# A graph-attention layer on eight cores: a unit's first row behind the chunk of its slot, and table steps and adjacency loads earlier in the projection stage

## The chip, the cores and the metric

The kernel runs on the eight cores of one Trainium2 chip. Each core has its engines: TensorE (PE, matrix multiplication), VectorE (DVE), ScalarE (ACT), GpSimd (POOL) and SyncE (SP, which issues the transfers here). A core computes 1024 of the 8192 rows of the output; the cores do not talk to each other. The metric is the device time of the slowest core in microseconds.

## What is computed

```python
h = relu(layernorm(x))                       # x: 8192 x 256
hp = (h @ W.T).reshape(n, 8, 32)             # 8 heads of 32
s_src, s_dst = einsum(hp, a_src), einsum(hp, a_dst)
attn = s_src[:, None] + s_dst[None, :] + adj[..., None] * We[:, 0] + be
attn = where(adj > 0, attn, -inf)
attn = softmax(leaky_relu(attn, 0.2), axis=1)
out = x + einsum('ijh,jhd->ihd', attn, hp) + h @ Wr.T + br
```

## The kernel before

**The projection stage** walks over the 64 tiles of 128 nodes. For each tile DVE takes the mean and variance (`stat`, `aggregate`), POOL the inverse root for a whole group of tiles (`root`, L627 to L633; groups of eight from tile 8 on), ACT normalises (`normal`, L763), PE transposes (`flip_x`, L1253), ACT copies (L770), PE projects (`project`, L1280), and DVE weighs the projected rows (L989), which SP stores in batches of four tiles (`store_table`, L461). POOL's program is a list by tile: a root where its group is due, the quarters of the logits (`quarter`, L646 to L654, and `split`, L663 to L671), and between them the **table steps** of the first three units of the next stage, placed by the table `TABLE_STEPS`. A unit's tables are built in four steps from its adjacency tile: step 0 (three passes, L602, L604, L606), step 1 (L610), step 2 (L613), step 3 (L616). Each engine runs its list in order, so a root waits behind every step that stands ahead of it.

SP's queue is a list too: x in parts of four tiles (`load_x`, L413), the adjacency of units 0 and 1 (`load_raw`, L435) and of unit 2 (`third_adj`, L487), and the stores. The stores of a quarter (`store_quarter`, L466 to L473) wait for POOL's split.

**The attention stage** goes through 44 units, eleven for each block of 256 output rows; a unit has six tiles, but unit 0 and the second unit of each later block (12, 23, 34) have four. For unit u and head m, PE adds a *row* into the unit's half of PSUM (`row`, L1352, V), DVE makes the *score* from it and the tables (`score`, L1094), ACT takes the exponential (`exp`, L819), and PE later multiplies it with the table in *chunks* (`chunk`, L1378 numerators, L1375 denominators). PE's order is a list of slots: even unit u has its row of head m in slot 16·(u/2) + 2m, an odd one five slots later, so every slot has one row and one chunk of 24 passes in the trace's count. Two units are in flight. When a unit's last score is done, ACT and DVE *inject* the next unit's adjacency into the same V, ACT the first four tiles (`inject`, L813), DVE the last two (`inject_last`, L1106). The new unit's first row (m = 0) waits for both, every other row for the score before it in its unit.

Of the kernel before, what the change touches and what calls it, by code (L numbers as in the profile page):

```python
# [53 lines left out]
XPARTS = [(0, 2), (2, 4)] + [(t, t + 4) for t in range(4, T, 4)]  # L54
XFIRST = 9
ROOTS = [(0, 2), (2, 4), (4, 8)] + [(t, t + 8) for t in range(8, T, 8)]
TABLE_STEPS = {13: (0, 0), 15: (0, 1), 18: (0, 2), 20: (0, 3), 23: (1, 0), 26: (1, 1), 28: (1, 2), 31: (1, 3),
               35: (2, 0), 39: (2, 1), 41: (2, 2), 44: (2, 3)}
SEL_AT = 1
WARM = 4  # L60
STEP = 5
# [3 lines left out]
def slot(u, m):  # L65

    return 16 * (u // 2) + 2 * m + STEP * (u % 2)
# [6 lines left out]
def size_of(u):  # L74
    return SIZES[u // UB][u % UB]

def first_tile(u):
    return sum(SIZES[u // UB][:u % UB])
# [55 lines left out]
def gat_layer(nc, x, adj_t, W, We, be, a_src, a_dst, br, W_t, Wr_t, out):  # L135
    ctx = ExitStack()
    with ctx:
# [272 lines left out]
        def _(sp):  # L410
            def load_x(n):
                lo, hi = XPARTS[n]
                sp.dma_start(xs[:, lo:hi, :], x[lo * P:hi * P, :].rearrange("(t p) c -> p t c", p=P))\  # L413
                  .then_inc(x_here[n], 16)
# [7 lines left out]
            load_x(3)  # L422
            load_x(4)
            sp.dma_start(be_all[:, :], be.partition_broadcast(P)).then_inc(be_here, 16)
            for n in range(5, XFIRST):
                load_x(n)

            def load_raw(u):
                ib, first, size = u // UB, first_tile(u), size_of(u)
                if u >= 2:  # L430
                    sp.wait_ge(tables_ready, u - 1)
                    sp.wait_ge(injected, u - 1)
                    if u >= 4:
                        sp.wait_ge(last_injected, u - 3)
                sp.dma_start(raw[:, u % 2, 0:size], adj_t[first * P:(first + size) * P, ib * IB:(ib + 1) * IB]  # L435
                             .rearrange("(n p) i -> p n i", p=P)).then_inc(adj_here[u % 2], 16)
# [9 lines left out]
            def load_sel(u):  # L446
                t, s = first_tile(u), u % SEL_RING
                if u >= SEL_RING:
                    sp.wait_ge(v_ready, OP[(u - SEL_RING, H - 1)] + 1)
                for a in range(size_of(u)):  # L450
                    strip = a // 2 * HALF
                    sp.dma_start(sel[strip + NS:strip + KR, s, a % 2], col_dram[:, t + a]).then_inc(sel_here[s], 16)

            def store_rs():
                sp.wait_ge(rs_ready, OT)
                sp.dma_start(resid_dram.rearrange("(t p) c -> p t c", p=P), rs).then_inc(rs_stored, 16)

            def store_table(b):
                rows, k = slice(b * BT * P, (b + 1) * BT * P), b % HS_RING
                sp.wait_ge(weighted, BT * (b + 1))  # L460
                sp.dma_start(table_dram[rows, :].rearrange("(t p) c -> p t c", p=P), hs[k]).then_inc(hs_stored[k], 16)  # L461

            def store_quarter(g):
                tiles = slice(g * QT, (g + 1) * QT)
                sp.wait_ge(quarter_split, g + 1)
                sp.dma_start(plain_dram[g * QT * P:(g + 1) * QT * P, C:].rearrange("(t p) c -> p t c", p=P),  # L466
                             over[:, tiles, :]).then_inc(quarter_stored, 16)
                sp.dma_start(col_dram[:, tiles].rearrange("k t h j -> (t h) k j"), q_split[:, :, P:])\
                  .then_inc(quarter_stored, 16)
                if g == 0:  # L470
                    sp.dma_start(split_dram.rearrange("k t h j -> (t h) k j"), q_split[:, :, 0:P])\
                      .then_inc(quarter_stored, 16)
                    sp.dma_start(row_dram.rearrange("t h j -> (t h) j"), q_full[:, 0:P]).then_inc(quarter_stored, 16)  # L473

            for b in range(NB):
                if b == OT // BT:
                    store_rs()
                if b:
                    store_table(b - 1)
                    if XFIRST + b - 1 < len(XPARTS):  # L480
                        load_x(XFIRST + b - 1)
                if b in (1, 3):
                    load_raw(b // 2)
                if b == 6:
                    sp.wait_ge(rs_stored, 16)
                    first = first_tile(2) * P
                    sp.dma_start(third_adj.rearrange("p (n i) -> p n i", i=IB),  # L487
                                 adj_t[first:first + size_of(2) * P, 0:IB].rearrange("(n p) i -> p n i", p=P))\
                      .then_inc(third_here, 16)
                for g in range(NQ - 1):  # L490
                    if b == (g + 1) * QT // BT + 3:
                        store_quarter(g)
                first = b - QT // BT - 4
                if first == 0:
                    sp.wait_ge(quarter_stored, 64)
                    sp.wait_ge(drow_ones, 1)
                    for k in range(HS_RING):
                        sp.wait_ge(hs_stored[k], 16)
                if 0 <= first < 3:

                    for j in range(STRIPS):
                        sp.dma_start(drow[j * HALF + first * H:j * HALF + (first + 1) * H, :, :]
                                     .rearrange("h b (q j) -> h (b q) j", j=P),
                                     split_dram[first, 0:OT].rearrange("q h j -> h q j")).then_inc(drow_here, 16)
                elif 3 <= first < 3 + SEL_RING:
                    sp.wait_ge(sel_ready, 2 * (first - 2))
                    load_sel(first - 3)
                    for n in range(PAIR_RING - 4):
                        if min(PAIRS[n][0], SEL_RING - 1) == first - 3:
                            load_pair(n)  # L510
# [67 lines left out]
        def _(gp):  # L578
# [101 lines left out]
            for t in range(T):  # L680
# [5 lines left out]
                for g in range(NQ - 1):  # L686
                    if t == (g + 1) * QT:
                        quarter(g)
                    if t == (g + 1) * QT + 9:
                        split(g)  # L690
                if t in TABLE_STEPS:
                    tables(*TABLE_STEPS[t])
            quarter(NQ - 1)
# [552 lines left out]
        def _(pe):  # L1246
# [87 lines left out]
            def row(u, m):  # L1334

                s, ib, halved = u % SEL_RING, u // UB, (u, m) in HALVED
                if m == 0:
                    pe.wait_ge(injected, u + 1)
                    if u >= 2:
                        pe.wait_ge(last_injected, u - 1)  # L1340
                    pe.wait_ge(sel_here[s], 16 * sum(size_of(w) for w in range(s, u + 1, SEL_RING)))
                strips = size_of(u) // 2
                steps = [(j, r) for r in range(2) for j in range(strips)]
                for j, r in sorted(steps) if halved else steps:
                    if m and r == 0 and j == 0 and (u, m - 1) in HALVED and halved:
                        pe.wait_ge(first_scored, HALVED.index((u, m - 1)) + 1)
                    elif m and (j, r) == (0, 0):
                        pe.wait_ge(e_ready, OP[(u, m - 1)] + 1)
                    elif m and halved and (j, r) == (1, 0):
                        pe.wait_ge(e_ready, OP[(u, m - 1)] + 1)  # L1350
                    rows, a = slice(j * HALF, j * HALF + KR), 2 * j + r
                    ins = mm(V[u % 2][:, a * IB:(a + 1) * IB], sel[rows, s, r, m, :], drow[rows, ib, :],  # L1352
                             start=False, stop=False, skip_group_check=True)
                    if halved and (j, r) == (0, 1):
                        ins.then_inc(first_ready, 1)
                ins.then_inc(v_ready, 1)
# [41 lines left out]
            def chunks_until(last):  # L1398
                while todo and todo[0][0] <= last:
                    chunk(*todo.pop(0)[1:])  # L1400

            for u, m in ORDER:
                row(u, m)
                if (u, m) == (0, 1):
                    pe.wait_ge(smax_spread, 1)
                    turn_quarter(NQ - 1)
                if slot(u, m) < CHUNK_AT[0]:
                    keep_warm(WARM)
                chunks_until(slot(u, m))
                if slot(u, m) in TURNS:  # L1410
                    turn_sums(*TURNS[slot(u, m)])
                if slot(u, m) in WIPES:
                    n = WIPES[slot(u, m)]
                    pe.wait_ge(turn_read, 2 * n + 2)
                    clear([turned[n % 2]]).then_inc(turn_wiped, 1)
# [68 lines left out]
```

## Time and profile before

| what | value |
|---|---|
| time, median of 3 runs | 763.33 us (763.14 to 765.97) |
| the profiled execution | 763.78 us, slowest core's span 761.4 us |
| busy in the span | PE 717.8 us (94%), DVE 685.1 (90%), ACT 644.2 (85%), POOL 603.7 (79%) |
| chain that ended last | DVE 67%, PE 13%, issue 8%, POOL 6% |
| x parts, issue to landing | 512 KB, 9.0 us (median) |

The span is the time from a core's first to its last instruction. The chain is followed back from the last instruction to what released each step. An engine that is idle and not on the chain costs nothing.

### The profile page before, as it was taken

How to read it: one execution, taken by the hardware profiler on the slowest of the kernel's cores; microseconds unless marked ns; L12 is line 12 of the kernel's file. 1: busy time of each engine (PE TensorE's matmuls, PEld its weight loads, DVE VectorE, ACT ScalarE, POOL GpSimd, SP SyncE). 2: the span in 40 equal slices, each digit the busy share in tenths (PEclk: the TensorE clock that was granted, in tenths of full speed). 3: DMA queues.
4: the chain of work that ended last, by engine and by line, in shares of the span. 5: the costliest groups of instructions: out<-in, count | busy, mean ns of one | idle time of the engine just before them, and what ended most of it. 6: DMA issues, size and time to landing. Idle time of an engine off the chain costs nothing.

```text
span 761.4 us, 24475 instructions; the slowest of 8 cores (756.8 to 761.4 us)
## 1 busy us (share of the span) xinstructions
PE 717.8 (94%) x10763; PEld 325.4 (43%) x10763; DVE 685.1 (90%) x754; ACT 644.2 (85%) x586; POOL 603.7 (79%) x388
## 2 busy tenths in 40 slices
PE   6899877999999999899999999999999999999995
PEld 4667652343444344343344343344344433443442
DVE  4888628999999998999999989999999999999981
ACT  2467645999999998899999989999999989999980
POOL 5379944589889869899989879999988889999400
PEclk7999989999999999999999999999999999999998
DMA  5798648234343243354343343344334334334100
GB/s 160 189 272 219 178 136 214 62 116 130 93 130 128 90 124 126 98 151 123 113 128 109 102 126 123 116 130 127 105 104 130 111 109 144 115 104 131 44 19 19
DMA packets 103692, 94.27 MB, mean 124 GB/s; under 512 B 16024, under 2 KB 102808, under 8 KB 103576
## 3 DMA queue, kind: packets, MB, share of 16 engines
q1 hardware_dynamic: 102216, 91.83, 40.2%
q8 instruction: 86, 1.41, 0.8%
q10 hardware_dynamic: 1360, 0.79, 0.4%
q14 instruction: 30, 0.25, 0.1%
HBM read 81.03 MB, written 11.57 MB: 122 GB/s over the span
## 4 chain that ended last, share of the span: by engine, by line
DVE 67%; PE 13%; issue 8%; POOL 6%; ACT 3%; DMA 1%; DVEq 1%; ACTq 0%; POOLq 0%
DVE ps L1094 59%; PE den_bank L1375 4%; PE num_bank L1378 4%; DVE v L1106 3%; ACT ps L819 2%; PE v L1352 2%; PE v L1280 1%; DMA ps<-in_L_gnn_W_t_dram 1%; POOL ps L629 1%; DVE ps L901 1%; POOL tbl L613 1%; POOL tbl L616 1%; PE num_bank L1280 1%; PE den_bank L1288 1%; DVE stage L989 1%
## 5 line engine op out<-in xcount | busy, mean ns | idle before, releaser
L1094 DVE SCALAR_TENSOR_TENSOR ps<-v,tbl 128x1536 f32<-128x1536 f32 (+2 forms) x357 | 575.2, 1679 | 7.7 <-PE v L1352 6.8
L819 ACT ACTIVATE ps<-ps,shift 128x1536 f32<-128x1536 f32 (+1 forms) x352 | 533.9, 1534 | 33.7 <-DVE ps L1094 13.3
L1378 PE MATMUL num_bank<-ps,table 128*32 128x256 f32 x4096 | 257.0, 383 | 0.0
L1375 PE MATMUL den_bank<-ps,table 128*1 128x256 f32 x4096 | 252.5, 378 | 0.0
L1378 PEld LDWEIGHTS num_bank<-ps,table 128*32 128x32 f32 x4096 | 115.5, 109 | 94.7 <-issue 36.1
L1352 PE MATMUL v<-drow,sel 27*128 27x256 bf16 x2048 | 139.5, 273 | 14.5 <-ACT v L813 10.7
L616 POOL TENSOR_TENSOR tbl<-tbl,pen 128x1536 f32<-128x1536 f32 (+1 forms) x44 | 149.3, 3394 | 3.4
L613 POOL TENSOR_TENSOR tbl<-pen,raw 128x1536 f32<-128x1536 f32 (+1 forms) x43 | 146.0, 3395 | 3.4
L1375 PEld LDWEIGHTS den_bank<-ps,table 128*1 128x1 f32 x4096 | 88.6, 83 | 112.6 <-issue 36.1
L1352 PEld LDWEIGHTS v<-drow,sel 27*128 27x128 bf16 x2048 | 40.8, 92 | 164.9 <-issue 97.2
L610 POOL TENSOR_SCALAR tbl<-raw 128x1536 f32<-128x1536 f32 (+1 forms) x43 | 61.6, 1433 | 42.2 <-DVE ps L1094 40.0
L602 POOL TENSOR_SCALAR pen<-raw 128x1536 f32<-128x1536 f32 (+1 forms) x43 | 61.4, 1428 | 9.7 <-POOL tbl L616 5.9
L606 POOL TENSOR_SCALAR pen<-pen 128x1536 f32<-128x1536 f32 (+1 forms) x44 | 63.5, 1442 | 3.6
L604 POOL TENSOR_SCALAR pen<-pen 128x1536 f32<-128x1536 f32 (+1 forms) x44 | 63.2, 1435 | 3.6
L1280 PE MATMUL v<-ps 128*128 128x280 f32 x204 | 59.4, 416 | 4.6 <-DVE stage L989 4.1
L813 ACT ACTIVATE v<-raw 128x1024 f32<-128x1024 f32 (+2 forms) x44 | 44.2, 1005 | 10.4 <-DVE ps L1094 5.7
L770 ACT ACTIVATE ps<-v 128x256 f32<-128x256 f32 x64 | 24.3, 380 | 30.9 <-PE v L1253 30.8
L763 ACT ACTIVATE ps<-ps 128x256 f32<-128x256 f32 x64 | 37.7, 591 | 14.4 <-POOL ps L633 14.4
L1280 PEld LDWEIGHTS v<-ps 128*128 128x128 f32 x204 | 36.3, 198 | 11.7 <-issue 5.9
L1253 PE MATMUL v<-eye,ps 128*128 128x128 f32 x128 | 26.1, 288 | 9.9 <-ACT ps L763 8.7
L1106 DVE TENSOR_SCALAR v<-raw 128x512 f32<-128x512 f32 x42 | 29.2, 695 | 4.5
L702 POOL TENSOR_SCALAR inlo<-rsum 128x16 f32<-128x16 f32 x4 | 1.0, 255 | 38.9 <-DVE rsum L1122 38.6
(137 smaller groups left out, 276.7 us busy)
## 6 DMA issues: line engine op xcount, KB each, us to landing
table<-table_dram SPq DMA_DIRECT2D x128, 264.0 KB, 3.6
raw<-in_adj_dram SPq DMA_DIRECT2D x40, 768.0 KB, 5.1
ps<-in_x_dram SPq DMA_DIRECT2D x15, 512.0 KB, 9.0
table_dram<-stage SPq DMA_DIRECT2D x8, 528.0 KB, 5.2
table_dram<-table SPq DMA_DIRECT2D x8, 528.0 KB, 5.1
sel<-col_dram SPq DMA_DIRECT2D x256, 6.0 KB
raw<-in_adj_dram SPq DMA_DIRECT2D x4, 512.0 KB, 3.9
resid_dram<-ps SPq DMA_DIRECT2D x1, 1024.0 KB, 11.1
```

The lines of the kernel that those rows point to most:

```text
L602: gp.tensor_scalar(pens, here, NEAR, 0.0, ALU.min, ALU.max).then_inc(pen_step, 1)
L604: gp.tensor_scalar(pens, pens, BIG, 1.0 / NEAR, ALU.mult, ALU.mult).then_inc(pen_step, 1)
L606: gp.tensor_scalar(pens, pens, -BIG, 1.0, ALU.add, ALU.mult).then_inc(pen_step, 1)
L610: gp.tensor_scalar(up, here, -(1.0 + KAPPA), 0.0, ALU.mult, ALU.add).then_inc(pen_step, 1)
L613: gp.tensor_tensor(down, pens, here, ALU.add).then_inc(pen_step, 1)
L616: gp.tensor_tensor(up, up, pens, ALU.add).then_inc(tables_ready, 1)
L819: nc.scalar.activation(here, here, ACT.Exp, bias=shift[:, m:m + 1], scale=scales[m]).then_inc(p_ready, 1)
L1094: ins = v.scalar_tensor_tensor(ps[:, u % 2, m, lo:hi], V[u % 2][:, lo:hi], 0.0, tbl[:, u % TBL_RING, bass.ds(which[m], 1), lo:hi].rearrang ...
L1280: ins = mm(projA[t % PROJ_RING][:, 0:C + LG], hnT[:, t % 4, c, :], wall[:, c, 0:C + LG], start=(c == 0), stop=(c == CK - 1))
L1352: ins = mm(V[u % 2][:, a * IB:(a + 1) * IB], sel[rows, s, r, m, :], drow[rows, ib, :], start=False, stop=False, skip_group_check=True)
L1375: ins = mm(DEN[part][g * D:g * D + 1, :], table[:, s, j, C + m:C + m + 1], p, start=False, stop=False, skip_group_check=True)
L1378: ins = mm(NUM[part][g * D:(g + 1) * D, :], table[:, s, j, m * D:(m + 1) * D], p, start=False, stop=False, skip_group_check=True)
```

## The change

On PE, `row` of a new unit (m = 0, from unit 2 on) now stands behind the chunk of its slot; all other rows keep their place. The split of the inject between ACT and DVE stays. On POOL, the table steps get other places. On SP, unit 0's adjacency is loaded ahead of four x parts, unit 1's at batch 1 instead of 3, unit 2's at batch 4 instead of 6.

```diff
-TABLE_STEPS = {13: (0, 0), 15: (0, 1), 18: (0, 2), 20: (0, 3), 23: (1, 0), 26: (1, 1), 28: (1, 2), 31: (1, 3),
+TABLE_STEPS = {7: (0, 0), 9: (0, 1), 10: (0, 2), 12: (0, 3), 14: (1, 0), 17: (1, 1), 20: (1, 2), 23: (1, 3),
...
-            for n in range(5, XFIRST):
-                load_x(n)
...
+            load_raw(0)
+            for n in range(5, XFIRST):
+                load_x(n)
...
-                if b in (1, 3):
-                    load_raw(b // 2)
-                if b == 6:
+                if b == 1:
+                    load_raw(1)
+                if b == 4:
                     sp.wait_ge(rs_stored, 16)
...
             for u, m in ORDER:
+                if m == 0 and u >= 2:
+                    chunks_until(slot(u, m))
                 row(u, m)
```

On PE, at the start of unit 2 (slots 15 to 17; `num_bank` and `den_bank` are chunks, `v` is a row, a chunk counts 12 instructions here):

```order
 L1375 MATMUL den_bank<-ps,table 1x256 x8
 L1352 MATMUL v<-drow,sel 128x256 x6
-L1378 MATMUL num_bank<-ps,table 32x256 x12
-L1352 MATMUL v<-drow,sel 128x256 x6
-L1378 MATMUL num_bank<-ps,table 32x256 x12
-L1352 MATMUL v<-drow,sel 128x256 x6
+L1378 MATMUL num_bank<-ps,table 32x256 x24
+L1352 MATMUL v<-drow,sel 128x256 x12
 L1375 MATMUL den_bank<-ps,table 1x256 x12
 L1352 MATMUL v<-drow,sel 128x256 x6
```

Two chunks now follow each other, then the new unit's first row and the other unit's next row; the same happens at each of the 42 starts from unit 2 on.

On POOL, from the end of quarter 0's split to the root of tiles 40 to 47 (L627 to L633); before:

```order
L671 CAST q_split<-q_mid 128x256
L610 TENSOR_SCALAR tbl<-raw 128x1536
L613 TENSOR_TENSOR tbl<-pen,raw 128x1536
L627 TENSOR_SCALAR ps<-ps 128x8
L629 TENSOR_TENSOR ps<-ps,halves 128x8
L631 TENSOR_TENSOR ps<-ps 128x8
L633 TENSOR_SCALAR ps<-ps 128x8
L616 TENSOR_TENSOR tbl<-tbl,pen 128x1536
```

and now:

```order
L616 TENSOR_TENSOR tbl<-tbl,pen 128x1536
L663 CAST q_split<-q_full 128x256
L665 TENSOR_TENSOR q_mid<-q_full,q_split 128x256
L667 CAST q_split<-q_mid 128x256
L669 TENSOR_TENSOR q_mid<-q_mid,q_split 128x256
L671 CAST q_split<-q_mid 128x256
L602 TENSOR_SCALAR pen<-ps 128x1536
L604 TENSOR_SCALAR pen<-pen 128x1536
L606 TENSOR_SCALAR pen<-pen 128x1536
L627 TENSOR_SCALAR ps<-ps 128x8
```

Steps 1 and 2 of unit 1 have moved ahead, step 3 of unit 1 stands ahead of the split, and step 0 of unit 2 (its adjacency lies in `ps`) stands between the split and that root.

On SP, the first loads; before:

```order
L424 DMA be_all<-in_L_gnn_be_dram 128x8
L413 DMA ps<-in_x_dram 128x4x256 x4
L461 DMA table_dram<-stage 128x4x264
L413 DMA ps<-in_x_dram 128x4x256
L435 DMA raw<-in_adj_dram 128x4x256
L456 DMA resid_dram<-ps 128x8x256
```

and now (line numbers of the changed file, three lower in these functions):

```order
L424 DMA be_all<-in_L_gnn_be_dram 128x8
L432 DMA raw<-in_adj_dram 128x4x256
L413 DMA ps<-in_x_dram 128x4x256 x4
L458 DMA table_dram<-stage 128x4x264
L413 DMA ps<-in_x_dram 128x4x256
L432 DMA raw<-in_adj_dram 128x6x256
L453 DMA resid_dram<-ps 128x8x256
```

Unit 0's adjacency (four tiles) goes out ahead of the four x parts, unit 1's (six tiles) takes its old place.

## Rows read from the trace of the kernel before

**Rows 1.** Busy time by stretch: PE, PEld, DVE, ACT, POOL; granted clock; DMA share, GB/s
```profile
100.00:110.00 10.00, 8.83 (x30) 6.63 (x31) 2.16 (x9) 5.78 (x16) 2.63 (x8) 0.68 0.26 85
...
396.18:424.40 28.22, 28.00 (x485) 11.42 (x482) 28.01 (x19) 26.92 (x19) 24.42 (x14) 1.00 0.34 108
```
**Rows 2.** Waits of DVE, 160 to 728 us: total us, times, longest
```profile
DVE ps L1094 <- PE v L1352: 4.5, 9, 0.6
DVE stage L1132 <- PE v L1392: 1.5, 2, 0.8
```
**Rows 3.** Timeline of ACT, tile 40's normalisation: start, us, [idle before <- releaser]
```profile
74.07 0.60 ACT L763 ACTIVATE ps<-ps 128x256 f32<-128x256 f32 x1 [0.99 <-POOL ps L633]
```
**Rows 4.** Timeline of PE: flips of tiles 40, 48, 55, 56, 59
```profile
74.78 0.38 PE L1253 MATMUL v<-eye,ps 128*128 128x128 f32 x2
...
87.33 0.44 PE L1253 MATMUL v<-eye,ps 128*128 128x128 f32 x2 [1.96 <-ACT ps L763]
...
95.64 0.38 PE L1253 MATMUL v<-eye,ps 128*128 128x128 f32 x2
...
100.50 0.69 PE L1253 MATMUL v<-eye,ps 128*128 128x128 f32 x2 [3.53 <-ACT ps L763]
...
106.94 0.38 PE L1253 MATMUL v<-eye,ps 128*128 128x128 f32 x2
```
**Rows 5.** Timeline of POOL in the projection stage
```profile
39.95 1.04 POOL L602 TENSOR_SCALAR pen<-raw 128x1024 f32<-128x1024 f32 x1 [1.80 <-DMA raw<-in_adj_dram]
...
45.28 0.20 POOL L627 TENSOR_SCALAR ps<-ps 128x8 f32<-128x8 f32 x1 [1.71 <-DVE ps L905]
...
56.30 0.20 POOL L627 TENSOR_SCALAR ps<-ps 128x8 f32<-128x8 f32 x1 [0.17 <-DVE ps L905]
...
58.87 1.47 POOL L602 TENSOR_SCALAR pen<-raw 128x1536 f32<-128x1536 f32 x1
...
63.54 0.40 POOL L663 CAST q_split<-q_full 128x256 bf16<-128x256 f32 x1
...
66.44 1.47 POOL L610 TENSOR_SCALAR tbl<-raw 128x1536 f32<-128x1536 f32 x1
68.00 3.45 POOL L613 TENSOR_TENSOR tbl<-pen,raw 128x1536 f32<-128x1536 f32 x1
71.53 0.20 POOL L627 TENSOR_SCALAR ps<-ps 128x8 f32<-128x8 f32 x1
...
73.99 3.45 POOL L616 TENSOR_TENSOR tbl<-tbl,pen 128x1536 f32<-128x1536 f32 x1
```
**Rows 6.** Waits of DVE for x, 0 to 125 us
```profile
DVE ps L901 <- DMA ps<-in_x_dram: 4.9, 3, 3.4
```
**Rows 7.** Timeline of SP's queue: issue of x tiles 60 to 63
```profile
76.42 0.51 SPq L413 DMA_DIRECT2D ps<-in_x_dram  x1
```
**Rows 8.** Timeline of all engines, starts of an odd and an even unit
```profile
404.12 1.03 ACT L813 ACTIVATE v<-raw 128x1024 f32<-128x1024 f32 x1 [0.15 <-DVE ps L1094]
...
404.73 18.39 DVE L1094 SCALAR_TENSOR_TENSOR ps<-v,tbl 128x1536 f32<-128x1536 f32 x11
...
405.21 0.40 PE L1352 MATMUL v<-drow,sel 27*128 27x256 bf16 x6 [0.22 <-ACT v L813]
...
406.94 0.39 PE L1352 MATMUL v<-drow,sel 27*128 27x256 bf16 x6
...
422.96 1.50 PE L1378 MATMUL num_bank<-ps,table 128*32 128x256 f32 x24
...
423.84 8.40 DVE L1094 SCALAR_TENSOR_TENSOR ps<-v,tbl 128x1536 f32<-128x1536 f32 x5
...
424.40 0.39 PE L1352 MATMUL v<-drow,sel 27*128 27x256 bf16 x6
```
**Rows 9.** Timeline of PE at the end: two chunks that follow each other
```profile
736.08 1.50 PE L1378 MATMUL num_bank<-ps,table 128*32 128x256 f32 x24
...
737.40 1.48 PE L1375 MATMUL den_bank<-ps,table 128*1 128x256 f32 x24
```

More of the change, by code:

```diff
@@ L56 @@
 ROOTS = [(0, 2), (2, 4), (4, 8)] + [(t, t + 8) for t in range(8, T, 8)]
-TABLE_STEPS = {13: (0, 0), 15: (0, 1), 18: (0, 2), 20: (0, 3), 23: (1, 0), 26: (1, 1), 28: (1, 2), 31: (1, 3),
-               35: (2, 0), 39: (2, 1), 41: (2, 2), 44: (2, 3)}
+TABLE_STEPS = {7: (0, 0), 9: (0, 1), 10: (0, 2), 12: (0, 3), 14: (1, 0), 17: (1, 1), 20: (1, 2), 23: (1, 3),
+               28: (2, 0), 33: (2, 1), 39: (2, 2), 47: (2, 3)}
 SEL_AT = 1
```

## The prediction

> **What bounds the kernel now.** I read the spans and clocks of the cores first, then the busy time by stretch, then each engine's timeline in the two stretches that the change touches. The slowest core needs 761.4 us; the first 115 are the projection stage, the rest the attention stage, where units of six tiles follow each other in pairs. In one pair of the attention stage, 28.22 us, VectorE (DVE) works 28.01 and TensorE (PE) 28.00 [rows 1]. Both are full. DVE is the one that ends last: over 568 us of that stage it waited for PE's rows only 4.5 us, and 1.5 more behind the turned sums [rows 2]. So no order of PE's work can gain more than about 6 us there, while a row that comes late costs DVE time one for one.
>
> In the projection stage the PE is the engine to follow. ScalarE (ACT) waits there for GpSimd's (POOL's) root of a group of eight tiles: 0.99 us at tile 40 [rows 3], and later longer. PE feels it as gaps of 1.96 us before tile 48's flip (87.33) and 3.53 before tile 56's (100.50) [rows 4]. Behind the second gap the granted clock is 0.68 over ten microseconds [rows 1], that is about 6.4 us at 1.2 instead of 2.4 GHz, and three tiles take 6.44 us (100.50 to 106.94) where seven took 8.31 before (87.33 to 95.64, 1.19 each) [rows 4]: 6.44 − 3 × 1.19 = 2.9 lost. By its late roots the stage loses 1.96 + 3.53 + 2.9 = 8.4 us.
>
> **The table steps (projection stage).** The change moves POOL work, it removes none. What counts is what stands ahead of each root. In order, four steps build one unit's tables. Durations from start to start on POOL [rows 5]: step 0 of a six-tile unit 63.54 − 58.87 = 4.67; step 1 68.00 − 66.44 = 1.56; step 2 71.53 − 68.00 = 3.53; step 3 its own 3.45; a root 73.99 − 71.53 = 2.46. Three POOL waits fall away, since POOL now arrives later than what it waited for or the load is earlier: 1.80 + 1.71 + 0.17 = 3.68 [rows 5].
>
> Root of tiles 32 to 39: before it stand steps 0, 1, 2 of unit 1 as well, 9.76. It starts at 56.30 + 9.76 − 3.68 = 62.4 and ends at 64.8. Tile 40's flip came 0.79 behind its root's end (73.99 to 74.78), so tile 32 can flip at 65.6; going back from tile 40 by 8 × 1.17 to 1.19 it flipped at about 65.3. Cost 0.3, swallowed by what comes next.
>
> Root of tiles 40 to 47: ahead of it now stand step 3 of unit 1 (3.45) and step 0 of unit 2 (4.67), 8.1 more. Start 71.53 + 8.12 − 3.68 = 75.97 instead of 71.53, **4.4 us later**, and it was already awaited (0.99 on ACT). Tile 40's flip goes from 74.78 to 79.2. PE has nothing else to do, so a gap of about 4 us opens there. The last two roots gain: ahead of tile 48's only a step 1 is added, so it comes 3.68 − 1.56 = 2.1 earlier than before, while PE reaches tile 48 no sooner than 79.2 + 8 × 1.19 = 88.7, after the 87.33 of before; tile 56's has less ahead of it than before. Their two gaps close.
>
> The clock: behind the gap of 3.53 it fell, the gap of 1.96 left it up. A gap of 4 is nearer to the first, so I take 2.9 again, now at tile 40. Sum from tile 40 on: +4.4 − 8.4 + 2.9 = **−1.1**. If the clock stays up it is −4.0; if all the moved loads disturb, about 0 (next).
>
> **The moved loads.** Unit 0's adjacency (512 KB) goes out ahead of four x parts, unit 1's two batches earlier, unit 2's two batches earlier. DVE waited for x only three times in the stage, 4.9 us, for the first parts [rows 6]. A later part is issued behind batch b's turn and read at tile 4b + 11, ten tiles or 12 us ahead at 1.19 each, and lands 9.0 us after its issue (the page's list of issues); 512 KB more ahead of four parts that are issued at 13 us and read from 26 us on is hidden. I count 0. What can hurt is SP's order: quarter 0's split now stands behind step 3 of unit 1, so its stores go out 1.56 + 3.53 + 3.45 − 3.68 = 4.9 later, and SP issues x tiles 60 to 63 behind them, at 76.42 before [rows 7]. Those stores took SP ten microseconds while older loads filled the queue; that queue will have drained, and PE itself is 4.4 late. I count 0; the bound is +2.
>
> **The row behind the chunks (attention stage).** In a slot PE does a row (0.4 us, it fills V for one score) and a chunk of 24 passes. Scores follow each other every 1.665 us, by the two merged lines of eleven and of five: (18.39 − 8.40) / 6; one alone lasts 18.39 − 10 × 1.665 = 1.74 [rows 8]. PE's slot takes 1.73 (405.21 to 406.94): PE loses about 0.08 per slot against DVE and catches up when DVE injects.
>
> Now take a new even unit, whose row starts at 424.40 and ends at 424.79. Its score follows the one at 423.84, so it is due at 423.84 + 1.665 = 425.50: 0.71 of lead. The change puts a second chunk ahead. A chunk took 1.44 before a row (422.96 to 424.40), but only 1.32 where a chunk follows it (736.08 to 737.40) [rows 9], so the row comes 1.44 − 0.12 = 1.32 later. PE gets some back: at the odd start before, its wait for ACT's inject (0.22) is gone, and the row at 406.94 may go as soon as its score ends, 404.73 + 1.74 + 0.06 = 406.53 (0.06 is what a released row took: inject ends 405.15, row starts 405.21) [rows 8]. That is 0.41. Stall of DVE: 1.32 − 0.41 − 0.71 + 0.06 = **0.26**. At odd starts, only five slots behind an even one instead of eleven, PE has lost six times 0.08 less, and the row is in time: 0. Of 21 even starts 5 lie in the ramp or beside four-tile units; 16 × 0.26 = +4.2.
>
> In the three stretches with a four-tile unit PE is the late engine. It now enters them 0.41 earlier, saves 0.12 at each of two starts and a wait of 0.22: 0.87 each, −2.6 in all (bounds 0 and the 6.0 of [rows 2]). Sum of this part: **+1.6**. Bounds of the stall: nothing, if PE's lead is larger than in the period that I read, and 0.38 with a full 1.44 at 21 starts, 8.0.
>
 By it the stall would be 0.38 and this part +3.5. The trace disagrees, with 1.44 against 1.32, and I go by the trace.
>
> **Sum.** The profiled execution took 763.78 us, 2.4 more than its span and 0.45 above the median of three runs, 763.33. 763.78 − 1.1 + 1.6 = 764.3, in terms of the median 763.8. A measurement tells about 0.5% (3.8 us) from no change: **the same**.
>
> **The rivals.**
> Faster: PE's clock stays at 2.4 GHz behind the one gap, or falls for a shorter time, and PE's lead covers the second chunk at even starts. Then −4.0 − 2.6 gives 763.78 − 6.6, about 757. For it: two gaps become one, and the lead grows to what the scores allow. Against it: the gap moves to tile 40 and grows to the size of the one that lowered the clock.
> Slower: the first row of each even unit comes a whole chunk later and DVE stops there. 0.38 at 21 starts, nothing back in the three stretches, nothing gained in projection: 763.78 + 8.0, about 771.5. It decides from about 0.3 at sixteen starts on without a return. For it: DVE has no slack of its own, and the lead at the slot before the inject is nearly used up. Against it: PE has 0.2 us in 28 to spare.
> The change does nothing: the wait on ACT's inject was no wait of DVE's, and roots late elsewhere cost the same; 763.8, the forecast's verdict by another way. I count it with the forecast.
>
> **How the numbers follow.** Forecast and no effect 0.55, faster rival 0.24, slower rival 0.21; the two rivals end beyond 0.5%, the forecast within it. The predicted time is 763.8. The range reaches from near the faster rival, 758, to 769, short of the slower bound. For the verdict alone, its own range is 760 to 767.
>
> **What would show it.** In the changed trace: tile 40's root starts near 76 and PE idles about 4 us before tile 40's flip, none before tiles 48 and 56; the granted clock falls there. The projection ends about 1 us earlier. In the attention stage DVE waits about a quarter of a microsecond for PE's row at even starts, and a pair takes 28.5 instead of 28.2; PE waits for ACT's inject nowhere; DVE's waits in the three stretches shrink by about a third. I am wrong if POOL reaches tile 40's root by 72, if x tiles 60 to 63 hold up DVE, or if DVE's waits at unit starts are over half a microsecond or at odd starts too.

## The result, and the profile after

The changed kernel takes 769.62 us (median of six runs, 768.55 to 771.36), the kernel before 763.61 (six runs, 761.97 to 765.97): ratio 1.0072, 95% interval 1.0053 to 1.0092. It is **slower by 0.7%**, 6 us. The forecast was 763.8, no change that can be told, with a range of 758 to 769. In some executions of the kernels below one die's cores run at a lower granted clock and the time is 2 to 4% longer; the ratios leave these out, the medians do not.

The profiled execution took 769.52 us; its slowest core, core 1, needs 767.7 (core 2 and 761.4 before). The start times of single instructions on the two cores split the difference by stretch (a score counts as one DVE instruction, the first two scores as two halves each):

| stretch on the slowest core, us | before | after | difference |
|---|---|---|---|
| start to the end of the last projection | 114.89 | 114.33 | −0.56 |
| to the first score | 5.37 | 5.37 | 0.00 |
| first to sixteenth score | 21.03 | 23.64 | +2.61 |
| to the first score of unit 42 | 566.80 | 570.95 | +4.15 |
| to the end | 53.30 | 53.40 | +0.10 |

The projection stage did nearly what was forecast. The loss has two parts: 2.6 us in the first scores, for which the forecast had no term, and 4.2 from there on, where it had 1.6. In the mean of the eight cores the three differences are −0.53, +1.57 and +4.62; one core has 3.1 more than the others in the last of them.

**Projection stage.** POOL's timeline of after, core 1: step 2 of unit 1, the root of tiles 32 to 39, step 3, step 0 of unit 2, the roots of tiles 40 to 47 and 48 to 55 (answers to [rows 5]):

```profile
60.30 3.45 POOL L613 TENSOR_TENSOR tbl<-pen,raw 128x1536 f32<-128x1536 f32 x1
63.83 0.20 POOL L627 TENSOR_SCALAR ps<-ps 128x8 f32<-128x8 f32 x1
...
66.29 3.44 POOL L616 TENSOR_TENSOR tbl<-tbl,pen 128x1536 f32<-128x1536 f32 x1
...
72.59 1.47 POOL L602 TENSOR_SCALAR pen<-ps 128x1536 f32<-128x1536 f32 x1
...
77.26 0.20 POOL L627 TENSOR_SCALAR ps<-ps 128x8 f32<-128x8 f32 x1
...
83.35 0.20 POOL L627 TENSOR_SCALAR ps<-ps 128x8 f32<-128x8 f32 x1
```

PE's flips of tiles 32 and 40, the only ones from 60 us on that waited (answer to [rows 4]):

```profile
67.02 0.44 PE L1253 MATMUL v<-eye,ps 128*128 128x128 f32 x2 [1.10 <-ACT ps L763]
...
80.44 0.69 PE L1253 MATMUL v<-eye,ps 128*128 128x128 f32 x2 [3.62 <-ACT ps L763]
```

The gaps of 1.96 and 3.53 ahead of tiles 48 and 56 have become one of 3.62 ahead of tile 40, and a new one of 1.1 ahead of tile 32.

**Clock.** Busy time by stretch, after, core 1: PE, PEld, DVE, ACT, POOL, granted clock, DMA share, GB/s (the last row is one settled pair, two units far from any four-tile one, and answers to [rows 1]):

```profile
79.00:89.00 10.00, 7.94 (x27) 5.87 (x27) 2.85 (x12) 5.34 (x15) 9.28 (x14) 0.66 0.29 87
120.00:130.00 10.00, 8.31 (x36) 2.20 (x34) 7.48 (x23) 4.44 (x4) 4.12 (x7) 0.68 0.95 271
...
399.60:428.16 28.56, 27.84 (x487) 11.62 (x480) 28.10 (x20) 26.96 (x19) 24.50 (x13) 1.00 0.35 107
```

It falls to 1.2 GHz at the gap at tile 40, as forecast, and on all eight cores (on core 1 from 79.2 on, while PE still waits for the flip at 80.44). It falls a second time at 123.6, among the first scores. Before, on core 2, the same stretch had 1.00:

```profile
120.00:130.00 10.00, 8.30 (x54) 2.74 (x53) 9.06 (x25) 5.54 (x6) 3.20 (x7) 1.00 0.91 263
```

The second fall is on six of the eight cores after, on two before (3 and 4). Cores with it need 23.6 to 23.7 us for the first sixteen scores (22.7 and 22.8 before), cores without it 21.0.

**Attention stage.** DVE's waits, after, 166 to 734 us, a stretch as long as that of [rows 2]:

```profile
DVE ps L1094 <- PE v L1352: 7.9, 23, 1.0
DVE stage L1132 <- PE v L1392: 1.5, 2, 0.8
```

Timeline of DVE and PE at an even and the next odd start, after, core 1 (answers to [rows 8]; L1106 is the inject, L1352 a row, L1378 and L1375 chunks, x24 a whole one):

```profile
399.00 0.70 DVE L1106 TENSOR_SCALAR v<-raw 128x512 f32<-128x512 f32 x1
399.60 1.75 DVE L1094 SCALAR_TENSOR_TENSOR ps<-v,tbl 128x1536 f32<-128x1536 f32 x1
401.60 6.75 DVE L1094 SCALAR_TENSOR_TENSOR ps<-v,tbl 128x1536 f32<-128x1536 f32 x4 [0.25 <-PE v L1352]
408.45 0.69 DVE L1106 TENSOR_SCALAR v<-raw 128x512 f32<-128x512 f32 x1
409.06 18.39 DVE L1094 SCALAR_TENSOR_TENSOR ps<-v,tbl 128x1536 f32<-128x1536 f32 x11
```

```profile
398.33 2.80 PE L1378 MATMUL num_bank<-ps,table 128*32 128x256 f32 x48
401.06 0.74 PE L1352 MATMUL v<-drow,sel 27*128 27x256 bf16 x12
401.73 1.48 PE L1375 MATMUL den_bank<-ps,table 128*1 128x256 f32 x24
403.41 0.39 PE L1352 MATMUL v<-drow,sel 27*128 27x256 bf16 x6 [0.21 <-DVE ps L1094]
...
407.23 1.50 PE L1378 MATMUL num_bank<-ps,table 128*32 128x256 f32 x24
408.55 1.48 PE L1375 MATMUL den_bank<-ps,table 128*1 128x256 f32 x24
409.96 0.39 PE L1352 MATMUL v<-drow,sel 27*128 27x256 bf16 x6
410.86 0.39 PE L1352 MATMUL v<-drow,sel 27*128 27x256 bf16 x6 [0.51 <-DVE ps L1094]
```

At the even start two chunks stand ahead of the row (398.33 to 401.06). The score that was due at 399.60 + 1.665 = 401.27 starts at 401.60: DVE stalls 0.33, the pair takes 28.56 instead of 28.22. PE idles 0.21 and 0.51 for DVE behind that: in the pair it works 27.84 of 28.56. PE is late once and early twice in a pair: a row that waits for a score cannot be drawn ahead to make up for the one that came late. At the odd start there is no stall. Over the stage, PE's wait has changed its releaser; its waits 120 to 735 us, after (before 10.7 us in 27 for ACT, 3.1 in 7 for DVE):

```profile
PE v L1352 <- DVE ps L1094: 19.2, 49, 1.5
PE v L1352 <- ACT v L813: 1.6, 3, 0.5
```

The change did what it says, it took nearly all of the wait on the inject away; PE then waits for DVE.

The chain that ended last now runs mostly through PE (before DVE 67%, PE 13%); shares of the span by engine:

```profile
PE 55%; DVE 34%; POOL 4%; issue 3%; DMA 2%; ACT 1%; DVEq 1%; ACTq 0%; POOLq 0%
```

### The profile page after: what moved, and what is told of

Read it like the earlier page. It is cut to its first block, busy times and chain, and to the rows that moved or that the text cites. A ratio compares the mean times of both kernels' runs of the same rounds, so it can differ in the third digit from the quotient of the medians.

```text
span 767.7 us, 24475 instructions; the slowest of 8 cores (763.3 to 767.7 us)
## 1 busy us (share of the span) xinstructions
PE 716.5 (93%) x10763; PEld 330.0 (43%) x10763; DVE 685.5 (89%) x754; ACT 645.4 (84%) x586; POOL 603.7 (79%) x388
## 3 DMA queue, kind: packets, MB, share of 16 engines
q8 instruction: 86, 1.41, 0.8%
## 4 chain that ended last, share of the span: by engine, by line
PE 55%; DVE 34%; POOL 4%; issue 3%; DMA 2%; ACT 1%; DVEq 1%; ACTq 0%; POOLq 0%
DVE ps L1094 28%; PE num_bank L1378 21%; PE den_bank L1375 18%; PE v L1352 9%; PE v L1280 3%; DVE v L1106 2%; DMA ps<-in_L_gnn_W_t_dram 1%; DVE ps L901 1%; POOL ps L629 1%; DMA ps<-in_x_dram 1%; PE v L1253 1%; PE num_bank L1280 1%; PE num_bank L1313 1%; PE v L1392 1%; POOL tbl L613 0%
## 5 line engine op out<-in xcount | busy, mean ns | idle before, releaser
L1378 PE MATMUL num_bank<-ps,table 128*32 128x256 f32 x4096 | 252.7, 383 | 0.0
L1375 PE MATMUL den_bank<-ps,table 128*1 128x256 f32 x4096 | 252.5, 378 | 0.0
L1352 PE MATMUL v<-drow,sel 27*128 27x256 bf16 x2048 | 139.1, 274 | 21.9 <-DVE ps L1094 19.7
L1378 PEld LDWEIGHTS num_bank<-ps,table 128*32 128x32 f32 x4096 | 117.6, 109 | 93.9 <-issue 31.7
L1375 PEld LDWEIGHTS den_bank<-ps,table 128*1 128x1 f32 x4096 | 90.8, 83 | 112.2 <-issue 31.7
L1352 PEld LDWEIGHTS v<-drow,sel 27*128 27x128 bf16 x2048 | 41.0, 92 | 166.3 <-DVE ps L1094 109.7
L1106 DVE TENSOR_SCALAR v<-raw 128x512 f32<-128x512 f32 x42 | 29.2, 695 | 4.5
L901 DVE BATCH_NORM_STATS2 ps<-ps 128x6 f32<-128x256 f32 x64 | 25.6, 415 | 7.5 <-DMA ps<-in_x_dram 7.5
```

Of the source, the lines that this page charges most:

```text
L1375: ins = mm(DEN[part][g * D:g * D + 1, :], table[:, s, j, C + m:C + m + 1], p, start=False, stop=False, skip_group_check=True)
L1378: ins = mm(NUM[part][g * D:(g + 1) * D, :], table[:, s, j, m * D:(m + 1) * D], p, start=False, stop=False, skip_group_check=True)
```

## The experiments

All twelve kernels were timed beside the kernel before (764.0 to 764.6). Each ratio is to it.

### The parts alone

**The row alone.** Tables and loads of before:

```diff
             for u, m in ORDER:
+                if m == 0 and u >= 2:
+                    chunks_until(slot(u, m))
                 row(u, m)
```

Expected: 

> The row behind the chunk alone, tables and loads as before. Theory (two terms): the attention stage brings the loss of the changed kernel through its even starts, 0.33 us at each, pair 28.56 instead of 28.22, from the 16th score to the last +4.4; the first sixteen scores take 21.0 on most cores as before, and the projection ends as before (112.8 in the mean): 763.6 + 4.4 = 768.0. Rival (the moved table steps and loads bring the loss): within 1 us of before, 764. Rival (the loss in the first sixteen scores belongs to the row order too): +7.0, 770.6.

Measured: 770.38 us, 1.0087 (1.0073 to 1.0101). The pair takes 28.56, and cores 2 and 4 need 568.96 from unit 2's first score to unit 42's, as after (before 565.1): the row's loss is the row's. But the other six need 1.5 to 3.1 more, since PE's clock falls again there. Busy time by stretch on core 0, and PE's rows at unit 3's start, behind a four-tile unit:

```profile
150.00:160.00 10.00, 8.35 (x118) 3.09 (x118) 9.40 (x7) 8.98 (x7) 9.60 (x6) 0.83 0.45 134
```

```profile
150.42 0.39 PE L1352 MATMUL v<-drow,sel 27*128 27x256 bf16 x6 [0.53 <-ACT v L813]
151.75 0.39 PE L1352 MATMUL v<-drow,sel 27*128 27x256 bf16 x6 [0.94 <-DVE ps L1094]
...
153.41 0.61 PE L1352 MATMUL v<-drow,sel 27*128 27x256 bf16 x6 [0.30 <-DVE ps L1094]
```

At the third of these waits or just behind it the clock falls for 3.4 us on five cores (from unit 2's first score to unit 4's 30.0 instead of 28.5), and once more near 637 us on six. No theory had these falls in it. The changed kernel has them on one core only. The time meets the third figure, 770.6, but not in its way: the first sixteen scores take 21.0 on five of eight cores.

**Table steps and loads alone.** The changed kernel without the three lines on PE above.

Expected: 

> Table steps and loads alone, PE's order as before. Theory (two terms): the projection ends 0.5 us earlier in the mean, but the first sixteen scores take 23.7 instead of 21.0 on most cores, because the granted clock falls at the start of the attention stage; after that every pair takes 28.22 as before: 763.6 - 0.5 + 2.6 = 765.7. Rival (the clock there falls by chance on some cores, whatever the tables): 21.0 on most cores, 763.1. Rival (my prediction's step for the projection): -1.1, 762.5.

Measured: 765.53, 1.0017 (1.0008 to 1.0026). From unit 2's first score on, every core is as before (565.15). The first sixteen scores take 21.0 on two cores, 22.3 on one and 23.6 to 23.8 on five. Busy time 122 to 132 us on core 4 (with a fall) and core 3 (without):

```profile
122.00:132.00 10.00, 8.84 (x42) 2.43 (x43) 6.93 (x7) 5.80 (x5) 6.05 (x8) 0.66 0.86 239
```

```profile
122.00:132.00 10.00, 9.40 (x68) 3.07 (x68) 9.46 (x9) 7.84 (x8) 6.16 (x8) 1.00 0.81 230
```

So the second fall comes with the projection part, not with the row: this is the first theory. Over the kernels here without added work on PE, those with the old table steps have it on 11 of 48 cores, those with moved ones on 16 of 24. The parts do not add up: alone the row costs 6.3 and the rest 1.5, together 6.0, and most of the falls that the row has alone do not come in the changed kernel.

**The loads alone.** The three moved loads of the change, table steps and PE as before.

Expected: 

> The moved adjacency loads alone, table steps and PE as before. Theory of the prediction (the loads are hidden): GpSimd's wait of 1.8 us for unit 0's adjacency goes, but its first roots wait for x anyway; projection end within 0.7 us of 112.8, time 763.5 to 764.5. Rival (512 KB ahead of four x parts hold up the x tiles behind them): VectorE waits 2 to 3 us more for x, 766.

Measured: 764.35, 1.0006 (0.9996 to 1.0016): nothing that can be told. DVE's waits for x grew from 4.9 to 6.6 us (after 7.5), and the projection ended at 113.0 in the mean of the cores (before 112.8). The loads cost nothing that reaches the end, as the prediction counted them.

### The row, taken apart

**Odd units alone** (`if m == 0 and u >= 2 and u % 2`), on the kernel before:

Expected: 

> Before, with the row behind the chunk at odd units alone. Theory (the second chunk eats the even start's lead, odd starts have room): no stall of VectorE at any start outside the stretches with a four-tile unit, pair 28.22 as before; those stretches lose 0.4 to 0.9 us less each: 763.6 - 1.2 = 762.4. Rival (each moved row costs the same, half of the loss belongs to the odd starts): pair 28.39, +2.2, 765.8.

Measured: 768.96, 1.0071 (1.0057 to 1.0085). The theory fell: DVE stalls 0.27 at the odd starts, and a pair takes 28.50. DVE's timeline, odd start, core 1 (the score was due at 408.00 + 1.665):

```profile
408.00 1.75 DVE L1094 SCALAR_TENSOR_TENSOR ps<-v,tbl 128x1536 f32<-128x1536 f32 x1
409.93 5.09 DVE L1094 SCALAR_TENSOR_TENSOR ps<-v,tbl 128x1536 f32<-128x1536 f32 x3 [0.18 <-PE v L1352]
```

**Even units alone** (`if m == 0 and u >= 2 and u % 2 == 0`):

Expected: 

> Before, with the row behind the chunk at even units alone. Theory: at even starts the row comes a chunk later (1.32) and nothing is got back at the odd start (0.41 in the changed kernel), so VectorE stalls 0.33 + 0.41 = 0.74 at each even start, pair 28.96, some 19 such starts: 763.6 + 14 = 777.6. Rival (PE makes up for it within the pair, since it has slack as soon as the pair is longer): pair 28.56 as in the changed kernel, 768.

Measured: 773.69, 1.0127 (1.0112 to 1.0143). The stall is 0.73 in the settled pairs, which take 28.96, as the theory had it to 0.01 (timeline on core 5; seven of the 20 stalls are smaller, 0.11 to 0.39, so the time is less than 777.6):

```profile
401.01 1.75 DVE L1094 SCALAR_TENSOR_TENSOR ps<-v,tbl 128x1536 f32<-128x1536 f32 x1
403.40 3.42 DVE L1094 SCALAR_TENSOR_TENSOR ps<-v,tbl 128x1536 f32<-128x1536 f32 x2 [0.64 <-PE v L1352]
```

The three stalls fit one account: even starts alone 0.73, odd starts alone 0.27, both 0.33 and 0. Moving the odd row too gives the even start 0.40 back (0.41 in the prediction), and the even stall gives the odd start its time. In each of the three orders a whole chunk is more than PE's lead.

**Two thirds of the chunk ahead of the row**, on the kernel before:

```diff
+                if m == 0 and u >= 2:
+                    for _ in range(2):
+                        if todo and todo[0][0] <= slot(u, m):
+                            chunk(*todo.pop(0)[1:])
```

Expected: 

> Tables and loads as before; at each start from unit 2 on two thirds of the slot's chunk stand ahead of the new unit's first row, the last third behind it. Theory (VectorE stalls by what the row is later than PE's lead): the row comes 0.43 us less late than with the whole chunk, more than the stall of 0.33 at even starts, so no stall is left in the settled pairs, 28.22; at the odd start behind a four-tile unit 1.11 becomes 0.7; time 764 to 765. Rival (any break in the order of row and chunk costs the same): pair 28.5, 768 to 770.

Measured: 763.45, 0.9988 (0.9978 to 0.9997), at the edge of what can be told. No stall is left in the settled pairs, 28.22 (DVE, even and odd start, core 1; the two scores behind each inject run on without a wait):

```profile
394.13 0.70 DVE L1106 TENSOR_SCALAR v<-raw 128x512 f32<-128x512 f32 x1
394.73 8.41 DVE L1094 SCALAR_TENSOR_TENSOR ps<-v,tbl 128x1536 f32<-128x1536 f32 x5
403.24 0.70 DVE L1106 TENSOR_SCALAR v<-raw 128x512 f32<-128x512 f32 x1
403.85 18.39 DVE L1094 SCALAR_TENSOR_TENSOR ps<-v,tbl 128x1536 f32<-128x1536 f32 x11
422.35 0.70 DVE L1106 TENSOR_SCALAR v<-raw 128x512 f32<-128x512 f32 x1
```

From unit 2's first score to unit 42's, cores without a fall of the clock need 563.4, 1.8 less than before: the stretches with a four-tile unit keep the gain (three cores lose 1.2 to 1.4 of it to a fall near 630 us). So the cost is a matter of how late the row is, not of the order being broken: within PE's lead it is free, and the stretches with a four-tile unit gain. The odd starts 13 and 35, behind a four-tile unit, still stall.

### The roots and the clock

**The roots first.** PE as before, loads as changed, table steps behind the roots that wait for them:

```diff
 TABLE_STEPS = {7: (0, 0), 9: (0, 1), 10: (0, 2), 12: (0, 3), 14: (1, 0), 17: (1, 1),
-               20: (1, 2), 23: (1, 3), 28: (2, 0), 33: (2, 1), 39: (2, 2), 47: (2, 3)}
+               22: (1, 2), 31: (1, 3), 39: (2, 0), 42: (2, 1), 47: (2, 2), 49: (2, 3)}
```

Expected: 

> PE's order of before, the changed loads, and the table steps of units 1 and 2 moved behind the roots that wait for them: step 2 of unit 1 behind the root of tiles 32 to 39, step 3 behind that of 40 to 47, steps 0 and 1 of unit 2 behind that of 48 to 55, its steps 2 and 3 behind the last root. Theory (GpSimd's order sets the projection stage; each root that stands behind steps is a gap on PE): root of tiles 40 to 47 starts near 69 instead of 77.3, none of the gaps of 1.2, 3.6 (changed kernel) or of 2.0, 3.5 (before) is left, no clock falls between 75 and 105, the projection ends near 106 instead of 112.6. The clock may still fall at the start of the attention stage (2.6). Time 764.0 - 6.5 + 1 = 758.5. Rival (another engine, or x, bounds the stage once the roots are early): ends not before 110, time 761 to 764.

Measured: 756.97, 0.9909 (0.9894 to 0.9923). The projection ends at 105.3 in the mean of the cores. POOL on core 4, the root of tiles 40 to 47:

```profile
69.28 0.20 POOL L627 TENSOR_SCALAR ps<-ps 128x8 f32<-128x8 f32 x1
```

PE has no gap over 0.9 us between 40 us and the projection's end on any core, and no fall of the clock there. It falls among the first scores on four of eight cores.

**And matrix work in PE's waits at the border of the stages** (products with zeros into half a PSUM bank that is free there, or added as zeros to the numerators' bank; the output is unchanged):

```diff
+            for _ in range(10):
+                mm(den_bank[:, IB:], zeros[:, 0:P], zeros[:, 0:IB], start=True, stop=True)
             pe.wait_ge(weighted, T)
...
+            keep_warm(2)
             pe.wait_ge(range_topped, 1)
...
                     turn_quarter(NQ - 1)
+                    keep_warm(5)
```

Expected: 

> The kernel with the table steps behind the roots, and in addition idle matrix work (zeros) on PE in its three waits between the last projected tile and the third score: ten of 256 columns, two and five of 512. Theory (the clock falls at the start of the attention stage because PE idles there 1.6, 0.7 and 1.5 us): no half clock near 120 on any core, the first sixteen scores take 21.0 on all cores, 2.6 less than without on those that had it: about 757. Rival (the clock there falls for what PE did tens of microseconds earlier): the same cores count as without the added work, time as without it or up to 1 us more.

Measured: 755.15, 0.9886 (0.9872 to 0.9901). All eight cores take 21.0 for the first sixteen scores. Busy time on core 1:

```profile
110.00:120.00 10.00, 9.12 (x55) 3.42 (x54) 7.71 (x25) 5.84 (x5) 1.73 (x5) 1.00 0.86 225
120.00:130.00 10.00, 9.78 (x101) 3.32 (x102) 10.00 (x9) 9.17 (x7) 4.43 (x3) 1.00 0.54 138
```

**The same work on the changed table steps and loads**, PE's rows as before:

Expected: 

> Table steps and loads as changed, PE's rows as before, with the same added idle matrix work at the stages' border as in the kernel above. Theory: the first sixteen scores take 21.0 on all cores instead of 23.6 on six of eight; 765.5 - 2.6 = 763. Rival: no change, 765.5.

Measured: 763.03, 0.9988 (0.9979 to 0.9997), 2.5 below the kernel without it. The second fall is gone on all cores. So the fall among the first scores needs PE's idling at the border: 1.60, 0.69, 0.21 and 1.48 us with short work between, the same on cores with and without the fall but for a first wait of 1.83 on some and a last one of 0.4 to 0.8 on some that fell. Why it falls on some of these cores only is not shown.

**And the gap at tile 40 filled too**, on the kernel above:

```diff
+                if t + 1 == 40:
+                    for _ in range(26):
+                        mm(den_bank[:, IB:], zeros[:, 0:P], zeros[:, 0:IB], start=True, stop=True)
                 if t + 1 < T:
                     flip_x(t + 1)
```

Expected: 

> Table steps and loads as changed, PE's rows as before, the added matrix work at the stages' border, and 26 more idle products of 256 columns (about 0.11 us each at the full clock, 2.8 in all) in the gap of 3.6 us ahead of tile 40's flip. Theory (the clock falls behind the gap because PE idles in it, and that costs 1.2 us for a fall of 3.4 us and 2.4 for one of 6.8): no half clock between 75 and 90, from tile 40's flip to the projection's end 31.3 on every core, where without this work it was 31.3 on two cores, 32.5 to 33.7 on six; 763.0 - 1.5 = 761.5. Rival (the clock falls there for other reasons): the same falls, 763.

Measured: 760.69, 0.9955 (0.9942 to 0.9969). From tile 40's flip to the projection's end it is 31.24 on every core. Without the filling it was 31.24 on two cores, 32.5 to 32.9 on four with a fall of 3.4 us, 33.7 and 33.9 on two with one of 6.8. Busy time 74 to 84 us on core 3, filled and (second fence) not:

```profile
74.00:84.00 10.00, 9.21 (x58) 7.33 (x58) 4.81 (x21) 4.51 (x13) 9.20 (x14) 1.00 0.91 197
```

```profile
74.00:84.00 10.00, 6.38 (x21) 4.51 (x20) 3.69 (x15) 3.32 (x10) 9.12 (x16) 0.66 0.59 173
```

A fall there costs 1.3 to 1.7 us when it lasts 3.4, and 2.4 to 2.9 when it lasts 6.8 (the kernel with the steps and loads alone counted in). Part of a fall lies in PE's wait, 1.2 of the 6.8 us on core 1 of the changed kernel (79.2 to 80.44). The Trainium skill (TensorE: Matmul & The Clock Gate, "HAM oscillation — how this bites in real kernels") counts the loss as half of the throttled time, which gives estimates of 1.7 and 3.4 here. The measured costs stay at or below these.

### All together

**The roots first and the added work, with the changed kernel's row:**

Expected: 

> The kernel with the roots first and the added matrix work, with the whole chunk ahead of each new unit's first row as in the changed kernel. Theory (the row's cost is the attention stage's alone): pair 28.56, the stage 4.4 longer whatever the projection stage does, and the clock falls again for 3.4 us at the starts of units 3 and 36 or so on most cores (1.1 to 1.5 each, as in the kernel with the row alone): 755.2 + 4.4 + 2.6 = 762.2, at least 759.6. Rival (with a clock kept up, PE's lead covers the chunk): 756.

Measured: 760.51, 0.9953 (0.9939 to 0.9967), 5.4 above the same kernel without the row. Six cores need 568.9 to 569.0 between the first scores of units 2 and 42, again 3.8 more; two have both falls at four-tile units and need 571.9. The row costs the same whatever the projection stage does.

**The roots first and the added work, with one third of the chunk ahead of the row** (`range(1)` in the edit above):

Expected: 

> The kernel with the roots first and the added matrix work, and one third of the slot's chunk ahead of each new unit's first row. Theory: the row is 0.47 later, inside the lead, so no stall; the waits of VectorE in the three stretches with a four-tile unit (6.9 us in all) shrink by up to 1: 754.2 to 755.2, pair 28.22. Rival: the split chunk costs PE one more change between chunk and row at each start (0.1), PE falls behind: pair over 28.3, 757 or more.

Measured: **753.03**, 0.9863 (0.9847 to 0.9879), the fastest. DVE's waits, 150 to 715 us:

```profile
DVE ps L1094 <- PE v L1355: 3.6, 9, 0.5
```

From unit 2's first score to unit 42's it needs 563.8, 1.3 less than before; the pair stays at 28.22.

## Why the prediction was wrong

**The table steps: right in the mechanism and nearly in the sum.** Root of tiles 40 to 47 at 77.26 (forecast 75.97), gap ahead of tile 40 3.62 (about 4), none before tiles 48 and 56, the clock falls behind the one gap, the stage ends 0.56 earlier (1.1). Tile 32 was later than forecast, a gap of 1.1 to 1.4 on all cores for the 0.3 worked out. The clock's term, 2.9, is 2.65 on core 1 (33.89 from tile 40's flip, where 31.24 is the time without a fall). But "the gap of 1.96 left it up" was read on core 2 alone: before, on cores 1, 3, 5 and 6, the clock fell for 3.4 us at 87.0 to 88.7, behind that very gap of 1.96 to 1.97 ahead of tile 48, and their gap ahead of tile 56 is then 1.83 to 1.90 instead of 3.53.

**What failed first: the sum had no term for the clock behind the projection's end.** That the clock falls behind the one gap, or stays up there, was all that the prediction said of it, as if one fall were all that could come. In the changed kernel a second fall follows among the first scores, +2.6 on six of eight cores. The waits there are in the kernel before too; they lower the clock on two of its cores. Over the nine kernels here without added work, 23 of the 34 cores whose clock had not fallen in the last twenty microseconds of the projection had the fall among the first scores, against 4 of the 38 where it had. So a gap moved away from the end of the stage does not simply give its 2.9 back. That this is seen on so many cores is shown; why the chip grants it so is not.

**What failed second: the row's term, +1.6 for a measured +4.2.** By its parts:

- The stall at a settled even start is 0.33, not 0.26. The row is 1.29 later, not 1.32 (398.33 to 401.06 is 2.73; one chunk ahead of a row took 1.44 [rows 8]). But a late row's score starts 0.54 behind the row's start (401.06 to 401.60), where 0.39 + 0.06 was counted: the 0.06 was what PE needs behind ACT [rows 8], not DVE behind PE. 1.29 − 0.41 − 0.71 + 0.15 = 0.32.
- Twenty even starts stall, not sixteen: also those in the ramp (the first units) and beside the four-tile units, at 0.11 to 0.39. In all 5.9, for 4.2.
- The 0 at odd starts holds in the settled pairs alone, and there by luck. Worked out from [rows 8] as at the even start, the odd row comes at 405.21 − 0.22 + 1.32 = 406.31 and ends at 406.71, and its score was due at 404.73 + 1.665 = 406.40: late too, and odd starts alone do stall 0.27. In the changed kernel the even start's stall gives them the time.
- Near the four-tile units the odd starts 13, 25 and 35 stall 1.11, 0.38 and 1.11: 2.6 that the prediction did not have. At 13 and 35 the score ahead is a four-tile one, which leaves the row 1.14 instead of 1.665. Waits of over half a microsecond and waits at odd starts were the prediction's own signs of being wrong.
- The stretches gave back more than the 2.6 forecast: the waits ahead of other scores shrink from 6.9 to 3.35, by half and not by a third, by 3.55 (counted as what a score starts later than its usual distance to the one before, which is more than the idle time of [rows 2]), and 0.7 come back ahead of L1118.

5.9 + 2.6 − 3.55 − 0.7 = 4.25, for 4.15 to 4.2 measured. The slower rival named this very stall, and its condition, "about 0.3 at sixteen starts on without a return", is what came: 0.33, with a return of which the odd starts took most back. It had a chance of 0.21. That its 771.5 lies near the measured time is in part luck, as it had no fall of the clock among the first scores in it. The faster rival failed on both counts: the clock fell, and PE's lead did not cover the chunk.

**Two chunks in a row.** A chunk ahead of a row still takes 1.41 after (408.55 to 409.96), one ahead of a chunk 1.32 (407.23 to 408.55); whether the change of weights or the row's waits cost the 0.09 is not shown. The Trainium skill (TensorE: Matmul & The Clock Gate, "Step-by-step: what each phase is for") says that PE loads the next weights ahead of products in flight, where the row groups do not conflict or the weights go to the background buffer. The prediction took it from this that the change would be free, and the rows do not show it free. The sum that it worked out by that, +3.5, still has the 0.12 saved at two starts in each of three stretches; without it the sum is 16 × 0.38 − 3 × 0.63 = +4.2. That this equals the measured loss is chance: no settled start stalls 0.38, and the loss has other parts.

**The moved loads, 0:** right (1.0006). DVE's waits for x have a fourth one, 1.61 us at 19 us (1.43 with the loads alone), which is made up for by the stage's end; none is for tiles 60 to 63, whose load went out a microsecond earlier than in [rows 7], not later. The answers to [rows 6] and [rows 7], from DVE's waits and SP's timeline of after:

```profile
DVE ps L901 <- DMA ps<-in_x_dram: 7.5, 4, 3.6
```

```profile
75.43 0.55 SPq L413 DMA_DIRECT2D ps<-in_x_dram  x1
```

## What to carry to other kernels

Where one engine is full and the other nearly, work put ahead of a hand-over was free here up to that hand-over's lead and cost what went beyond it: put a part ahead, not all. Work the lead out at every kind of start, and with the time that the waiting engine needs when the hand-over comes late (0.54 from row to score here, not 0.45). Where a stage waits for short steps on a third engine, order that engine's list by who waits: five table steps put behind the roots ended the stage 7 us earlier. When a gap of PE moves, read the granted clock on every core, not on the slowest alone, and past the stage's end; idle products in known waits kept it at 2.4 GHz here and paid for themselves.

## What was not expected of the hardware

- The granted clock falls not only at one gap of 3.6 us (on 21 of 24 cores of three kernels), but also behind one of 1.96 (four of eight cores before) and at several waits of 0.2 to 1.8 us with work between them: at the border of the stages, and at unit 3's start (0.53, 0.94 and 0.30). It falls on some cores and not on others that wait alike; at these places it came back after 3.4 or 6.8 us.
- With products in these waits it fell on none of the 40 cores of five kernels at the border, and on none of eight at tile 40.
- Everything else in the attention stage repeats closely: without a fall, the 565.1 us between the first scores of units 2 and 42 differ by less than 0.2 over the cores and over all kernels with the same order of rows.
